# KS scaled into R by ACT and v subtracted by DVE from four heads at once, in a gated delta-rule attention with FFN

**Profiler page.** How to read it: one execution, slowest core, us unless ns; L and a number is a source line. 1 busy time by engine, 2 the same in 40 slices (tenths; PEclk the granted TensorE clock), 3 DMA queues, 4 the chain that set the end, 5 groups by cost and what they waited for, 6 DMA issues and landing times.

```text
span 652.4 us, 15567 instructions
## 1 busy us (share of the span) xinstructions
PE 595.6 (91%) x5073; PEld 490.3 (75%) x5073; DVE 551.9 (85%) x2056; ACT 442.6 (68%) x1510; POOL 322.7 (49%) x408
## 2 busy tenths in 40 slices
PE   6667899999989999999899999998999886999996
PEld 6555768776968787769687868696878663999995
DVE  2988989999999999999999999999999975555554
ACT  3434759796867697868676978686779695462331
POOL 2536282846472728374727293737272822143332
PEclk9668999999999999999999999999999997999999
DMA  7250100030111010201110101010000220000000
GB/s 241 101 98 5 62 1 34 2 82 1 35 34 35 32 33 3 80 4 33 34 47 20 34 3 34 1 34 9 26 8 29 92 103 0 2 1 2 17 18 33
DMA packets 11951, 23.85 MB, mean 37 GB/s; under 512 B 2144, under 2 KB 5600, under 8 KB 11488
## 3 DMA queue, kind: packets, MB, share of 16 engines
q1 hardware_dynamic: 11872, 22.87, 12.1%
HBM read 21.75 MB, written 1.11 MB: 35 GB/s over the span
## 4 chain that ended last, share of the span: by engine, by line
PE 67%; DVE 14%; issue 7%; ACT 7%; POOL 3%; DMA 0%; SPq 0%; POOLq 0%; DVEq 0%; ACTq 0%
PE bank L491 8%; PE bank L726 6%; PE bank L510 6%; PE bank L808 6%; PE bank L712 5%; PE bank L740 4%; DVE conv L1239 3%; PE bank L824 3%; PE bank L733 3%; ACT bank L997 2%; PE bank L621 2%; PE bank L689 2%; PE bank L702 2%; PE bank L592 2%; PE bank L612 2%
## 5 line engine op out<-in xcount | busy, mean ns | idle before, releaser
L1239 DVE SCALAR_TENSOR_TENSOR conv<-bank,w_conv,conv 128x256 f32<-128x256 f32 x288 | 128.7, 478 | 10.6 <-ACT conv L868 5.3
L1656 POOL TENSOR_TENSOR HF<-zsub,cst 128x256 f32<-128x256 f32 x32 | 22.5, 723 | 142.2 <-DVE zsub L1281 142.2
L1277 DVE TENSOR_TENSOR zprod<-sub,zsub 128x20 f32<-128x20 f32 (+15 forms) x512 | 81.2, 199 | 0.0
L1281 DVE TENSOR_REDUCE zsub<-zprod 128x4 f32<-128x20 f32 (+15 forms) x512 | 75.3, 188 | 0.0
L491 PE MATMUL bank<-xb_hi,w_hi 128*128 128x262 f32 x192 | 64.4, 336 | 6.2 <-ACT bank L997 4.6
L868 ACT ACTIVATE conv<-bank,w_conv 128x256 f32<-128x256 f32 x96 | 43.7, 469 | 29.0 <-PE bank L491 21.5
L510 PE MATMUL bank<-wo,OT 128*128 128x256 f32 x256 | 61.6, 385 | 0.0
L1552 POOL TENSOR_TENSOR rms<-ssum,pw 128x8 f32<-128x8 f32 x16 | 26.2, 1636 | 69.8 <-DVE ssum L1215 69.8
L491 PE MATMUL bank<-xb_lo,w_hi 128*128 128x262 f32 x192 | 56.4, 294 | 0.0
L491 PE MATMUL bank<-xb_hi,w_lo 128*128 128x262 f32 x192 | 56.0, 292 | 0.0
L1590 POOL TENSOR_TENSOR sub<-coef 128x256 f32<-128x256 f32 (+1 forms) x64 | 55.6, 888 | 0.0
(11 more groups left out here) (178 smaller groups left out, 1893.3 us busy)
## 6 DMA issues: line engine op xcount, KB each, us to landing
DT<-cum_rows SPq DMA_DIRECT2D x16, 512.0 KB, 4.9
w_raw<-wqkvT SPq DMA_DIRECT2D x3, 768.0 KB, 7.4
wg_raw<-wgT SPq DMA_DIRECT2D x4, 512.0 KB, 5.6
wo<-owT SPq DMA_DIRECT2D x4, 512.0 KB, 5.0
x_res<-xtok SPq DMA_DIRECT2D x2, 512.0 KB, 6.1
ff_all<-wgateT SPq DMA_DIRECT2D x1, 1024.0 KB, 4.7
ff_all<-wupT SPq DMA_DIRECT2D x1, 1024.0 KB, 8.3
ff_all<-wdownT SPq DMA_DIRECT2D x1, 1024.0 KB, 10.2
```

The source lines that it names most:

```text
L1239: stt(out=conv[:, m], in0=view[:, :, HALO - i:XW - i], scalar=w_conv[:, bj * TILES + m, TAPS - 1 - i:TAPS - i], in1=conv[:, m], op0=ALU.mu ...
L1277: tt(out=zprod[:, b, :, 0:t + 1], in0=sub[:, b, :, t, 0:t + 1], in1=zsub[:, b, :, 0:t + 1], op=ALU.mult).then_inc(z_prod.sem, 1)
L1281: nc.vector.tensor_reduce(zsub[:, b, :, t + 1], zprod[:, b, :, 0:t + 1], AX.X, ALU.add)\
```

**Starting point.**

- median of 3 runs (lowest to highest): 657.66 us (657.2 to 657.97)
- profiled execution: 654.17 us, span 652.4 us
- TensorE (PE) busy: 595.6 us, 91%
- DVE busy: 551.9 us, 85%
- ACT busy: 442.6 us, 68%
- GpSimd (POOL) busy: 322.7 us, 49%
- DMA queue of SyncE, share of 16 engines: 12.1%
- chain that ended last: PE 67%, DVE 14%, issue 7%, ACT 7%, POOL 3%
- mean granted TensorE clock: 0.967 of full speed

**Task.**

```python
def step(Sstate, inp):
    q_t, k_t, v_t, a_t, b_t = inp
    Sstate = Sstate * a_t[..., None, None]
    v_pred = jnp.einsum('bhk,bhkv->bhv', k_t, Sstate)
    delta = (v_t - v_pred) * b_t[..., None]
    Sstate = Sstate + jnp.einsum('bhk,bhv->bhkv', k_t, delta)
    o_t = jnp.einsum('bhk,bhkv->bhv', q_t, Sstate)
    return (Sstate, o_t)
...
o = o * jax.lax.rsqrt(jnp.mean(o * o, axis=-1, keepdims=True) + EPS) * out_norm_w
o = o * jax.nn.silu(g)
return o.reshape(B, S, H * DV) @ o_w.T
...
x = _layernorm(x + attention(x)); x = _layernorm(x + ffn(x))
```

**Patch.** In the 12 steps with a state, ACT now multiplies each head's KS (in PSUM) by its decay and writes it to R, batch 0 after it has scaled batch 0 of the last output, batch 1 after batch 1. DVE then subtracts v, broadcast over the four heads, in one instruction for each batch instead of four that did both. TensorE may reuse the PSUM bank of KS once ACT has read it.

```diff
--- before.py
+++ after.py
@@ -299,6 +299,7 @@
         eps_done, w_done, tts_done, pt_done = (
             sig("eps_done", 1), sig("w_done", 6), sig("tts_done", 2), sig("pt_done", 2))
         z_prod, z_done = sig("z_prod", B * BLK), sig("z_done", B * BLK)
+        ks_scaled = sig("ks_scaled", 2, FIRST_C)
         r_done, dd_done, o_done, s_done, gate_done = (
             sig("r_done", 2, FIRST_C), sig("dd_done", 2, LAST_C), sig("o_done", 2), sig("s_done", 2, LAST_C), sig("gate_done", 2))
         var_done = sig("var_done", 1)
@@ -319,7 +320,7 @@
                 "QK": [(pt_done, chain, b + 1)],
                 "T": [(qss_done, chain, b + 1)], "K": [(ktok_done, build, 1)], "V": [(v_done, build, 1)],
                 "G": [(gm_done, build, 2)],
-                "KS": [(r_done, chain, b + 1)], "g": [(gate_done, chain, b + 1)],
+                "KS": [(ks_scaled, chain, b + 1)], "g": [(gate_done, chain, b + 1)],
                 "O": [(ot_done, chain - 1 if chain is not None else None, b + 1)],
             }[tile.rstrip("01")]
 
@@ -1053,9 +1054,17 @@
                     ff_high(2)
                 if build is not None and build < LAST and group_start(build + 1):
                     w_high(build + 1)
-                if finish:
-                    for b in range(B):
+                for b in range(B):
+                    if finish:
                         scale_o(last_step, b)
+                    if run and stateful(chain):
+
+                        ks_ready.wait(act, chain, b + 1)
+                        delta_ready.wait(act, last_step, b + 1)
+                        for h in range(GRP):
+                            last = fn(R[:, b, h], fill[FILL.index(f"KS{b}") % 3][:, h * D:(h + 1) * D], ACT.Copy,
+                                      scale=tcol(T_EG, c, b, j, h))
+                        last.then_inc(ks_scaled.sem, 1)
                 if finish:
                     keep_ot(last_step, 0, fill[FILL.index("O0") % 3])
                     keep_ot(last_step, 1, bankO)
@@ -1360,10 +1369,9 @@
                         ks_ready.wait(dve, chain, b + 1)
                         v_done.wait(dve, chain, 1)
                         osq_done.wait(dve, last_step, b + 1)
-                        for h in range(GRP):
-                            last = stt(out=R[:, b, h], in0=fill[FILL.index(f"KS{b}") % 3][:, h * D:(h + 1) * D],
-                                       scalar=tcol(T_EG, c, b, j, h), in1=v_tok[p][:, b], op0=ALU.mult, op1=ALU.subtract)
-                        last.then_inc(r_done.sem, 1)
+                        ks_scaled.wait(dve, chain, b + 1)
+                        tt(out=R[:, b], in0=R[:, b], in1=v_tok[p][:, b].unsqueeze(1).broadcast_to([P, GRP, D]), op=ALU.subtract)\
+                            .then_inc(r_done.sem, 1)
 
                     qss_done.wait(dve, chain, 2)
                     var_done.wait(dve, last_step, 1)
```

**Effect.** Slower: a run takes 1.8% more time than it did.

| | before | after |
|---|---|---|
| median | 657.76 us (4 runs, 657.2 to 657.97) | 668.83 us (4 runs, 668.04 to 671.77) |
| ratio, 95% interval | | 1.0178 (1.0146 to 1.0209) |
| span of the profiled execution | 652.4 us | 667.3 us |
| PE, DVE, ACT, POOL busy | 595.6, 551.9, 442.6, 322.7 us | 602.9, 544.1, 467.0, 329.9 us |
| chain that ended last | PE 67%, DVE 14%, ACT 7%, issue 7% | PE 62%, ACT 12%, DVE 12%, issue 9% |

The change makes the kernel slower by 11.1 us. DVE did get 7.8 us less to do, and ACT 24.4 us more. The spans of the two profiled executions differ by more, 14.9 us, since that of the kernel before took 654.17 us, less than any of its runs in the table. The ratios leave out times more than 1.5% above the lowest of their kernel: two of ten in the last but one experiment, 663.5 us each.

The account below looks back on a forecast made before the run. TensorE was taken to set the pace, DVE and ACT fractions of a microsecond behind; delays of 0.3 to 0.6 us in each of 9 to 12 steps gave about 4.5 us more, so 662.2 us, range 657.3 to 667.5.

Parts of the forecast that it names:

- The step that failed: Three steps where ACT splits weights first: KS is ready in time, so nothing is lost, 0 us.
- that of O: DVE's subtraction of O, same size as the new ones, takes 1.28 us for two; used to price them.
- ACT's wait for KS, the cause that was forecast: ACT, in order, stands 1.1 us before scaling KS 0; OT 0.8 us late, DVE's R some 0.9 us later.
- a path through the copy of Hn: Behind OT, ACT runs without idle time to Hn's copy; some 0.6 us reach Hn, TensorE sees 0.3.
- A second path: DVE's next taps and W strips come later too, on which TensorE already waits at times; no separate size.
- The gain: Two subtractions replace DVE's eight scalings, freeing DVE of 0.9 us in each of 12 steps with a state.

Follow-up runs that it names:

- the last but one experiment: Against the kernel before: ACT scales KS behind both batches of the output, in nine steps; old form of R in the three weight steps; 653.81 us, ratio 1.0003.
- the one with both edits: The change, but ACT scales KS in place in PSUM and behind both batches of the output; 653.79 us, ratio 1.0000 to the kernel before.

**Why the prediction was wrong.**

The direction was forecast, slower, and so was one of the two causes. The time was not: 662.2 us was forecast with a range to 667.5, and 668.83 us was measured.

The slowdown has two causes and no third that shows: DVE's new subtraction is held by a long instruction of GpSimd in three steps, and ACT waits for KS in the ordinary ones. With both undone the kernel took what it took before, ratio 1.0000 (0.9973 to 1.0028). The first was not forecast, and without it the time would have been within the range: 1.0110 of 657.76 us is 665.0 us.

**The cause that was not forecast.** In three of the sixteen steps, the weight steps, GpSimd forms the low part of the next weights (w_lo) in one instruction of 3.4 us, and DVE's new subtraction falls into it. It reads both inputs from SBUF, and it is held until GpSimd has ended: 3.02 us instead of 0.69. TensorE then stands 2.64 us instead of 1.25. With the old form put back in these three steps alone the ratio fell from 1.0178 to 1.0108; with GpSimd's instruction cut into six, and all else as in the change, to 1.0132, and the subtraction to 1.00 us; with the scaled KS left in PSUM, so that the subtraction has one input in SBUF, to 1.0110, and the subtraction ran in the middle of GpSimd's instruction at 0.69 us. Of the three intervals the first (1.0061 to 1.0156) just overlaps that of the change (1.0146 to 1.0209), the third (1.0076 to 1.0144) lies below it, and the second (1.0078 to 1.0187) shows nothing by itself: there the shorter subtraction is the evidence. With ACT's order mended and the hold left, the ratio was 1.0158; with the order left and the hold gone, 1.0110. The Trainium skill, page "SBUF — State Buffer", section "Who interferes with whom", states that a DVE instruction with two SBUF inputs contends with a GpSimd instruction that reads SBUF. Its section "SBUF: two separate sides" states that the one that starts first keeps the shared ports for its whole instruction and the other blocks fully. By that rule the old R, with one input in PSUM, is free and the new one is not; the traces agree, 3.02 us against 0.69.

**The step that failed: "in the three steps where ACT splits weights first, KS is ready in time and nothing is lost".** That KS is ready is right; ACT did not wait for it there. But these steps lost the most: delta, the product of the inverse and R, came 1.63 us later behind the start of KS (8.74 against 7.11), in an ordinary step 0.48 us (6.07 against 5.59). The time of the subtraction had been taken from that of O, 1.28 us for two, which reads one input from PSUM. The size was near, 0.64 us forecast for one and 0.69 measured where none is held, but the comparison left out where the inputs lie. The trace of before held the sign: eps, an instruction of eight elements a row, took 2.79 us there beside w_lo, and 0.57 us in an ordinary step.

**ACT's wait for KS, the cause that was forecast.** ACT was to stand 1.1 us for KS in ordinary steps and stood 1.18. OT, the copy that follows in ACT's order, was forecast 0.8 us late and was 0.67; DVE's R and what follows it 0.9 us, and HT, the other factor of delta, was 1.2 late (6.34 against 5.16 from the start of KS to its end). That mechanism was right: with KS scaled behind both batches of the output, an edit of ACT's order alone, these steps were back at 5.59 us. Its price was too low. Forecast were 4.5 us, 0.7% of the kernel; with the hold gone but ACT's order kept, 1.1% stayed (1.0076 to 1.0144 with KS left in PSUM), some 7 us.

**How it reaches TensorE.** Forecast was a path through the copy of Hn at the end of the step, of which TensorE would see 0.3 us a step. TensorE's waits for Hn did not grow by more than 0.1 us in the whole span. The path is more direct, as an ordinary step of the kernel before and one of the kernel after show (PEld is TensorE's weight load):

```profile
357.07 0.74 DVE L1375 TENSOR_TENSOR HT<-bank,DT 64x256 f32<-64x256 f32 x2
358.24 1.87 PEld L712 LDWEIGHTS bank<-R,HT 128*128 128x128 f32 x16
```

```profile
362.83 0.75 DVE L1383 TENSOR_TENSOR HT<-bank,DT 64x256 f32<-64x256 f32 x2
363.30 1.86 PEld L713 LDWEIGHTS bank<-R,HT 128*128 128x128 f32 x16 [0.23 <-DVE HT L1383]
```

HT used to end 0.43 us before delta's first weight load (357.81 and 358.24), so 1.2 us of lateness could not be absorbed there, and delta itself, whose first batch needs the first HT only, started 0.48 us later. A second path was named in the forecast without a price, DVE's taps for the next chunk: in the last step of each of the first three groups TensorE now waits 0.47 us for them (kvT), where it did not wait before; with both causes undone that wait is gone.

**The clock, left out of the sum.** Between step 1 and the last step the kernel before ran at the full clock throughout. The change spent some 13.7 us of its profiled execution at half clock there, in three stretches, two of them from the end of TensorE's waits of 2.64 us in the second and the third weight step. Behind the same wait in the first weight step the clock stayed full. Of the 16.4 us by which the time from step 0 to step 14 grew in the traces, what repeats in each group of four steps makes 10.5; the other 5.9 us lie in the four step intervals that hold nearly all of these stretches. With KS left in PSUM and ACT's order kept it was six stretches and 20.5 us, and there nearly all that steps 1 to 14 grew by (10.5 us) lies in the step intervals that hold them: so small a delay (0.16 us to delta, 0.46 us for kvT once in four steps) still left 1.1%. The last step grew by 3.2 us more, and that is clock too, since its KS matmuls took 3.72 us for 1.98; but the kernel with ACT's order mended and the old form in the weight steps had the same there in one execution (3.71 us) and was not slower (1.0003), so it is not put down to the change.

**The two causes don't add.** With the long instruction's hold alone (ACT's order mended) the ratio was 1.0158, with ACT's order alone 1.0110, with both 1.0178, with neither 1.0000. So which of the two is the larger is not settled: taking away the hold saves 0.7% where ACT's order is kept, and ACT's order costs 1.1% where there is no hold. One reason shows in the traces: mending the order moved batch 0's subtraction beside GpSimd's long instruction, where it took 3.58 us and the other one behind it 1.12 us, so delta came 9.31 us behind KS instead of 8.74 and the hold was dearer than in the change. A second would be that each cause takes away from the full clock what the other has taken already; that is argued and not shown, as no run held the clock fixed.

**The gain.** DVE was to be freed of 0.9 us in each of 12 steps, 10.6 us, and was of 7.8, since three subtractions took 3.02 us. Nothing came of it, as forecast. Even with both causes removed, and DVE's subtractions at their best, the time is that of before (0.9973 to 1.0028): TensorE set the pace, and its waits for the W strips stayed at 7.3 us.

**What to carry to other kernels.**

Before an instruction is put in the place of another on DVE, look where its inputs lie and what GpSimd runs at that moment: with one of its two inputs in PSUM the subtraction stayed at 0.69 us beside a 3.4 us instruction of GpSimd, with both in SBUF it took 3.02. Look at the rare steps of a loop as well as the common one; with the old form in three of sixteen the excess fell from 1.8% to 1.1%. Work given to an engine with idle time is free only behind the point at which its input is there: the same scalings cost 1.1% ahead of it and nothing a few instructions later.

**What the runs showed of the hardware.**

- DVE is let in between two instructions of GpSimd: with the 3.4 us instruction cut into six (0.72 us each where undisturbed, 4.61 us in all) the held subtraction took 1.00 us, and the piece whose start it overlapped 1.17 us.
- It goes both ways: GpSimd's 128x2 power took 0.70 us before, and 1.16 us after, where a DVE subtraction with both inputs in SBUF had started 0.10 us ahead of it. With KS left in PSUM it stayed at 0.70 us.
- A DVE instruction of eight elements a row with its one input and its output in SBUF (eps) is held until the end of GpSimd's instruction as a large one is: 2.79 us before, 1.49 us when it came later into the same instruction. So two inputs in SBUF are not the only case that is held.
- The change and the kernel with KS behind both batches each have three TensorE waits before delta in the weight steps, of 2.64 and 3.45 us. The granted clock went to 0.50 within 0.7 us of the end of five of the six, and stayed at 1.00 behind one of 2.63 us. None of the six waits of 1.25 us in the same place, in the kernel before and in the one with both edits, was followed by it.
- Shorter waits were followed by it too, though not each time: with KS left in PSUM the clock fell 0.5 us behind a pair of waits of 0.46 and 0.66 us, less than 1.5 us apart, in all three groups, and in the change it stayed full behind the same pair.
